# A graph layer with a routed network: x loaded in two layouts, a rewritten scalar chain, and a second layer taken by halves

**Profile.** The page is one execution under the profiler, slowest core; times in us unless marked ns, Lnnn a source line. Parts: engine busy times, 40 slices in busy tenths (PEclk is TensorE's granted clock), DMA queues, the critical chain, the costliest instruction groups (busy, mean ns, idle before and its releaser), DMA issues.

```text
span 374.8 us, 6901 instructions
## 1 busy us (share of the span) xinstructions
PE 332.5 (89%) x1767; PEld 260.6 (70%) x1767; DVE 272.2 (73%) x683; ACT 236.5 (63%) x547; POOL 80.5 (21%) x130
## 2 busy tenths in 40 slices
PE   0970089999999999999999999998599999999996
PEld 0860054468688687786877868843499999999995
DVE  0898877247998889988889898946646666666671
ACT  1585185259787795886968959446355565556553
POOL 3000000001343212032120320221522433433310
PEclk9996579999999999999999999999989999999999
DMA  5999919899999999999999999440001111111111
GB/s 159 368 414 424 413 21 289 308 314 333 403 327 337 414 361 369 402 334 411 371 383 366 369 403 342 161 169 0 0 21 25 30 28 25 25 28 28 24 25 30
DMA packets 32549, 86.69 MB, mean 231 GB/s; under 512 B 14480, under 2 KB 14992, under 8 KB 30864
## 3 DMA queue, kind: packets, MB, share of 16 engines
q1 hardware_dynamic: 31408, 82.77, 60.5%
q0 software_dynamic: 1120, 3.67, 2.8%
HBM read 82.24 MB, written 4.19 MB: 231 GB/s over the span
## 4 chain that ended last, share of the span: by engine, by line
PE 80%; DVE 9%; issue 3%; ACT 3%; POOL 2%; DMA 1%; SPq 1%; POOLq 0%; DVEq 0%; ACTq 0%
PE banks L1127 22%; PE banks L1091 11%; PE banks L1093 11%; PE banks L1092 11%; PE banks L1070 7%; PE banks L1079 6%; PE banks L1138 5%; DMA xm<-x 1%; POOL ga L429 1%; DVE sc L739 1%; PE banks L996 1%; PE banks L1048 1%; PE banks L1114 1%; ACT adj_hi L525 1%; DVE adj_lo L836 1%
## 5 line engine op out<-in xcount | busy, mean ns | idle before, releaser
L836 DVE TENSOR_TENSOR adj_lo<-raw,adj_hi 128x1024 fp32r<-128x1024 f32 x98 | 116.6, 1228 | 30.2 <-ACT adj_hi L525 28.3
L525 ACT ACTIVATE adj_hi<-raw 128x1024 fp32r<-128x1024 f32 x98 | 102.5, 1065 | 40.9 <-DMA raw<-adj_t 28.3
L617 ACT ACTIVATE work<-banks,f_w 128x128 f32<-128x128 f32 x160 | 58.8, 368 | 45.5 <-PE banks L1127 36.3
L1091 PE MATMUL banks<-adj_hi,xt_hi 128*128 128x512 f32 x196 | 80.5, 411 | 0.4 <-DVE adj_lo L836 0.4
L1093 PE MATMUL banks<-adj_hi,xt_lo 128*128 128x512 f32 x196 | 76.5, 390 | 0.0
L1092 PE MATMUL banks<-adj_lo,xt_hi 128*128 128x512 f32 x196 | 76.3, 389 | 0.0
L940 DVE TENSOR_TENSOR f_w<-weff,ws 128x1028 f32<-128x1028 f32 x40 | 49.2, 1235 | 28.4 <-ACT work L617 27.9
L461 POOL COPY f_h<-raw 128x128 f32 x80 | 37.0, 492 | 62.1 <-PE banks L1127 56.4
L1127 PE MATMUL banks<-work,f_w 128*128 128x128 f32 x320 | 46.7, 290 | 0.9 <-ACT work L617 0.5
L1127 PE MATMUL banks<-f_h,f_w 128*128 128x128 f32 x320 | 43.2, 279 | 3.1 <-POOL f_h L461 3.1
L1127 PEld LDWEIGHTS banks<-work,f_w 128*128 128x128 f32 x320 | 39.1, 192 | 8.3 <-ACT work L617 8.3
(11 more groups left out here) (186 smaller groups left out, 351.0 us busy)
## 6 DMA issues: line engine op xcount, KB each, us to landing
raw<-adj_t SPq DMA_DIRECT2D x112, 512.0 KB, 6.4
weff<-wr_t SPq DMA_DIRECT2D x4, 2056.0 KB, 27.2
raw<-adj_t SPq DMA_DIRECT2D x8, 1024.0 KB, 8.2
out_t<-rl SPq DMA_DIRECT2D x80, 32.0 KB, 1.4
xr<-x POOLq DMA_DIRECT2D x8, 256.0 KB, 7.4
xm<-x SPq DMA_DIRECT2D x4, 512.0 KB, 6.8
x2t_dram<-x2t_out POOLq DMA_DIRECT2D x6, 256.0 KB, 6.8
x2t<-x2t_dram SPq DMA_DIRECT2D x1, 1536.0 KB, 6.8
```

The lines of the kernel that those rows point to most:

```text
L525: nc.scalar.activation(adj_hi[:, part_of(par, h), :], unit[h % RING], ACT.Copy).then_inc(hi_made, 1)
L617: nc.scalar.activation(dst[:, k * P:(k + 1) * P], bank[first + k][:, 0:P], ACT.Relu, bias=weights[:, at:at + 1]).then_inc(made, 1)
L836: V.tensor_tensor(adj_lo[:, at, :], unit[h % RING], adj_hi[:, at, :].bitcast(F32), ALU.subtract).then_inc(lo_made, 1)
L1091: T.matmul(bank[par][:, :], xt_hi[:, t, :], hi, start=(t == 0), stop=False)
```

**Timings so far.**

| what | value |
|---|---|
| median of the timed runs | 378.17 us |
| profiled execution, its own time | 376.28 us |
| its span in the trace | 374.8 us |
| busy: TensorE / VectorE / ScalarE / GpSimd | 332.5 / 272.2 / 236.5 / 80.5 us |
| mean granted TensorE clock | 0.966 |
| HBM read / written | 82.24 / 4.19 MB |
| chain that ended last | PE 80%, DVE 9%, issue 3%, ACT 3%, POOL 2% |

**Reference program.**

```python
# x (4096,128), adj (4096,4096), layernorm without gain
def gnn(x):                                   # hyperbolic layer, curvature 1
    h = proj(mobius_matvec(weight, x))        # x @ W.T, then tanh(|mx|/|x| * artanh(|x|)) * mx/|mx|
    h = proj(mobius_add(h, proj(expmap0(bias))))
    s = adj @ logmap0(h)                      # logmap0: artanh(|h|) * h/|h|
    h = proj(expmap0(s))
    return proj(expmap0(relu(logmap0(h))))
def ffn(x):                                   # 64 groups of 64 tokens, each group routed to one of 16 experts
    h = relu(x @ Wi.T + bi)                   # 256 wide
    for l in range(2):
        h = relu(h @ Ws[l].T + bs[l] + h @ Wr[l, route].T + br[l, route] + h)
    return h @ Wo.T + bo
x = x + gnn(layernorm(x))
x = x + ffn(layernorm(x))
```

**Change tried.** x is also passed in transposed and loaded in four parts, each behind the same part of x; the TensorE transposes and their copies go, and ScalarE makes all squares. On VectorE the statistics come first, and the scalar chain is rewritten: small instructions that do not depend on a link are issued beside it. The routing tables move behind the gains, into block 0, and so do their small matmuls. The warming matmuls (6 in place of 9) are issued after the second artanh is asked for. After block 7 its rows are transposed into two banks, for VectorE and ScalarE; its layer Wi goes by halves of its tokens; the first two weight sums are moved. In the slots the second layer takes the halves of its input in the outer loop.

```diff
...
+H0_PARTS = 2 * BLOCKS + 2
+H0_ON_DVE = (0, 1, 2, 3, 4, 14, 16)
...
+        mx_pair = [pairs[n][:, :, 0:2 * (D + 1)].rearrange("p a (t d) -> p a t d", t=2) for n in range(3)]
...
+        def h0_at(n):
+            if n < KH * (BLOCKS - 1):
+                return n % KH, slice(n // KH * ROWS, (n // KH + 1) * ROWS)
+            j = (n - KH * (BLOCKS - 1)) // KH
+            return n % KH, slice(N - ROWS + j * ROWS // 2, N - ROWS // 2 + j * ROWS // 2)
...
-            sp.dma_start(r_int[:, 0:GROUPS], route.rearrange("(a n) -> a n", a=1).to_broadcast([GROUPS, GROUPS])).then_inc(route_loaded, 16)
-            sp.dma_start(r_int[:, GROUPS:GROUPS + 1], route.rearrange("(n a) -> n a", a=1)).then_inc(route_loaded, 16)
             sp.dma_start(w_sb, w).then_inc(w_loaded, 16)
             sp.dma_start(b_col[:, :], bias.rearrange("(p a) -> p a", a=1)).then_inc(w_loaded, 16)
             for n in range(4):
                 sp.dma_start(xm[:, n * 8:(n + 1) * 8, :],
                              x.rearrange("(p t) d -> p t d", p=P)[:, n * 8:(n + 1) * 8, :]).then_inc(x_loaded[n], 16)
+                sp.dma_start(xt_in[:, n * 8:(n + 1) * 8, :], x_t[:, n * 8:(n + 1) * 8, :]).then_inc(xt_loaded[n], 16)
+            sp.dma_start(r_int[:, 0:GROUPS], route.rearrange("(a n) -> a n", a=1).to_broadcast([GROUPS, GROUPS])).then_inc(route_loaded, 16)
+            sp.dma_start(r_int[:, GROUPS:GROUPS + 1], route.rearrange("(n a) -> n a", a=1)).then_inc(route_loaded, 16)
...
-            def copy_x(g):
-                act.wait_ge(x_in_psum, g + 1)
-                if g >= 2:
-                    act.wait_ge(mx_in_psum, g - 1)
-                nc.scalar.activation(work[:, g % 2, :], bank[g % 2], ACT.Copy).then_inc(x_turned, 1)
-            copy_x(0)
             for g in range(QUADS):
-                if g + 1 < QUADS:
-                    copy_x(g + 1)
                 act.wait_ge(mx_in_psum, g + 1)
-                mx = mx_pair[g % 2]
+                mx = mx_pair[g % 3]
                 act.wait_ge(stats_made, 4 * g + 4)
                 nc.scalar.activation(xm[:, 4 * g:4 * g + 4, :].rearrange("p (a t) d -> p a t d", a=2), mx[:, :, :, 0:D],
                                      ACT.Copy).then_inc(mx_copied, 1)
                 nc.scalar.activation(row[18][:, 4 * g:4 * g + 4].rearrange("p (a t) -> p a t", a=2), mx[:, :, :, D],
                                      ACT.Copy).then_inc(mx_copied, 1)
-                if g >= SQUARES_ON_ACT:
-                    if g >= SQUARES_ON_ACT + 2:
-                        act.wait_ge(squares_summed, g - SQUARES_ON_ACT - 1)
-                    nc.scalar.activation(sq[:, g % 2, :].rearrange("p (a t d) -> p a t d", a=2, t=2), mx[:, :, :, 0:D],
-                                         ACT.Square).then_inc(mx_squared, 1)
-                    continue
+                if g >= 2:
+                    act.wait_ge(mx_squared, g - 1)
...
             support(BLOCKS - 1, 1)
-            squares(BLOCKS - 1, 1, work[:, 0, :])
-            relu_squares(BLOCKS - 1, work[:, 0, :])
+            act.wait_ge(last_rows, 2)
+            act.wait_ge(norms_asked, BLOCKS - 1)
+            for q in range(TILES):
+                ins = nc.scalar.activation(sq[:, 0, q * D:(q + 1) * D], bank[3][:, q * D:(q + 1) * D], ACT.Square,
+                                           accum_out=ga[:, 0, q:q + 1])
+            ins.then_inc(rows_squared, 1)
...
+            act.wait_ge(ln_turned, BLOCKS)
+            nc.scalar.activation(xnt[:, N - ROWS:N - ROWS // 2], bank[4][:, 0:ROWS // 2], ACT.Copy).then_inc(xnt_copied, 1)
...
+            def link(ins):
+                chain[0] += 1
+                ins.then_inc(dve_step, 1)
+                next(beside[0], None)
+                dve.wait_ge(dve_step, chain[0])
...
+            for t in range(KT):
+                stats(t)
...
+            def inverse_root(dst, src, width):
+                ti, tf = tmp_i[:, 0:width], tmp_f[:, 0:width]
+                link(V.tensor_scalar(ti, src.bitcast(I32), 1, None, ALU.logical_shift_right))
+                link(V.tensor_scalar(dst.bitcast(I32), ti, -1.0, float(0x5F3759DF), ALU.mult, ALU.add))
+                for _ in range(3):
+                    link(V.tensor_tensor(tf, dst, dst, ALU.mult))
+                    link(stt(tf, tf, -0.5, src, ALU.mult, ALU.mult))
+                    link(stt(dst, tf, 1.5, dst, ALU.add, ALU.mult))
...
+            def series(ask):
+                V.tensor_scalar(row[11], row[10], 0.25, None, ALU.is_ge)
+                V.tensor_scalar(row[0], row[10], 0.25, None, ALU.is_lt)
+                link(V.tensor_tensor(row[1], row[10], row[10], ALU.mult))
+                link(V.tensor_scalar(row[5], row[1], ATANH_SERIES[0], None, ALU.mult))
                 for c in ATANH_SERIES[1:]:
-                    link(stt(row[17], row[17], c, row[16], ALU.add, ALU.mult))
-                link(stt(row[17], row[17], 1.0, row[10], ALU.add, ALU.mult))
-                meanwhile()
+                    link(stt(row[5], row[5], c, row[1], ALU.add, ALU.mult))
+                link(stt(row[5], row[5], 1.0, row[10], ALU.add, ALU.mult))
+                link(V.tensor_tensor(row[5], row[5], row[0], ALU.mult))
+            def logarithms(ask):
                 dve.wait_ge(fn_done, ask)
-                link(V.tensor_tensor(row[12], row[12], row[13], ALU.subtract))
-                link(stt(row[12], row[12], 0.5, row[17], ALU.mult, ALU.subtract))
-                link(V.tensor_tensor(row[12], row[12], row[11], ALU.mult))
-                link(V.tensor_tensor(o, row[12], row[17], ALU.add))
-            def rows_of(first, count):
-                return sc[:, first:first + count, :].rearrange("p a t -> p (a t)")
-            def sum_squares(g):
-                dve.wait_ge(mx_squared, g + 1)
-                V.tensor_reduce(row[3][:, 4 * g:4 * g + 4], sq[:, g % 2, :].rearrange("p (t d) -> p t d", d=D),
-                                AX_X, ALU.add).then_inc(squares_summed, 1)
+                V.tensor_tensor(row[12], row[12], row[13], ALU.subtract)
+                yield
...
+            dve.wait_ge(mx_squared, QUADS)
             link(V.tensor_scalar(row[2], row[3], MIN_SQ, None, ALU.max))
-            inverse_root(row[6], row[2], KT, link)
-            V.tensor_tensor(row[19], row[19], row[5], ALU.mult)
+            def first_artanh():
+                for _ in range(6):
+                    yield
+                yield from logarithms(2)
+                V.tensor_tensor(row[19], row[5], row[12], ALU.add)
+                yield
+                yield
+                V.tensor_tensor(row[19], row[19], row[24], ALU.mult)
+                yield
+            beside[0] = first_artanh()
+            inverse_root(row[6], row[2], KT)
...
+            beside[0] = denominators()
+            inverse_root(row[8], row[4], KT)
+            V.tensor_tensor(row[24], row[8], row[16], ALU.mult)
             link(V.tensor_tensor(row[6], row[4], row[8], ALU.mult))
-            link(V.tensor_scalar(row[19], row[6], MAX_NORM, None, ALU.min))
-            artanh(row[19], row[19], 5)
-            link(V.tensor_tensor(row[19], row[19], row[8], ALU.mult))
-            link(stt(row[21], row[21], fac, row[19], ALU.mult, ALU.mult))
+            link(V.tensor_tensor(row[6], row[6], row[17], ALU.mult))
+            V.tensor_scalar(row[10], row[6], MAX_NORM, None, ALU.min).then_inc(fn_asked, 1)
+            dve.wait_ge(fn_asked, 3)
+            def second_artanh():
+                V.tensor_tensor(row[20], row[20], row[24], ALU.mult)
+                yield
+                V.tensor_tensor(row[21], row[21], row[24], ALU.mult)
+                for _ in range(4):
+                    yield
+                yield from logarithms(5)
+            beside[0] = second_artanh()
+            series(5)
+            link(V.tensor_tensor(row[19], row[5], row[12], ALU.add))
+            V.tensor_tensor(row[21], row[21], row[19], ALU.mult)
             V.tensor_tensor(row[20], row[20], row[19], ALU.mult).then_inc(gains_ready, 1)
...
+            def known(ins):
+                met[0] += 1
+                ins.then_inc(meta_step, 1)
+            def tables():
+                dve.wait_ge(route_loaded, 32)
+                known(V.tensor_copy(r_f[:, :], r_int[:, :]))
+                yield
...
+                    next(beside[0], None)
...
+            dve.wait_ge(last_rows, 1)
+            V.tensor_scalar(work[:, 0, :], bank[1], 0.0, None, ALU.max).then_inc(relu_made, 1)
+            dve.wait_ge(relu_made, BLOCKS)
+            for q in range(TILES):
+                rows = work[:, 0, q * D:(q + 1) * D]
+                ins = V.scalar_tensor_tensor(out=rl[:, q * D:(q + 1) * D], in0=rows, scalar=1.0, in1=rows,
+                                             op0=ALU.mult, op1=ALU.mult, accum_out=ga[:, 1, q:q + 1])
+            ins.then_inc(relu_squared, 1)
             post(BLOCKS - 1, 1, 0)
-            for n in range(2, 5):
-                h0_half(n)
+            for n in range(5):
```

(293 more changed lines are left out.)

131 lines of the change are left out of this document (32 added, 99 removed).

**Predicted.** It took TensorE to bound 60 to 228 us (busy 167.63 of 168) and a VectorE chain the start. 378.2 - 11 (start) - 2.5 (between last block and slots) was given as about 364.5, taken as 364 us, range 360 to 369.

**Effect.** Change in run time: -5.9%.

The changed kernel takes 355.75 us (median of 4 runs, 354.34 to 356.76) against 377.93 us: ratio 0.941, 95% interval 0.937 to 0.946.

A forecast was written before the change was run, and what follows sets the result against it.

The forecast's parts named there:

- the slots as running without a gap: In the slots: one takes 2.05 + 0.45 us without a gap, instructions left as they are, so no gain expected.
- the first tanh at 28 us: At the start: the tanh request comes at 28 us, 8 earlier than 36.43.
- ScalarE's squares setting the pace: At the start: eight quads of copy and four accumulated squares on ScalarE, about 1.85 us, set the first part.
- 11 us net: At the start: gains 10 us earlier, warming about 3 more, less half clock, table matmuls and data waits; net 11 us.
- the 3 us forecast: At the start: warming matmuls run beside the chain, which gives about 3 us more.
- the 1 us allowed for half clock: At the start: about 1 us of half clock set against the gain.
- Up to 1 us of waiting for data: At the start: up to 1 us lost, since 2 MB more go ahead of the adjacency and expert weights.
- 0.5 us of small matmuls: At the start: 0.5 us of table matmuls set against the gain.
- the forecast sum: Between the last block and the slots: norms, last rows and gather together give net 2 to 3 us.
- the norms and of finishing the last rows by halves: Between last block and slots: norms about 1 us sooner, last rows finished about 1 us sooner on two engines.
- the gather: Between last block and slots: it ran against four weight sums, released TensorE at 268.65 us, and becomes shorter.
- The way to slower: Long stretch: if transfers set its pace, early start is lost and 2 MB cost 6 us, about 382 us; slower 0.03.

**Why the forecast had the direction and missed the size.**

**The main cause was missed: a bubble in every slot.** The forecast read the slots as running without a gap and expected nothing there: it said that the change leaves those instructions as they are, although the change reorders the second layer in them. They gave 11.8 of the 22 us, and 10.3 of these come from a wait that returned in every slot. Before the change TensorE waited in the slots for the relu of the second half of the first layer's output, 0.2 us in 16 of 16 slots of the traced stretch. With the second layer by halves of its input put alone into the kernel before, it took 366.53 us against 378.55 us, and a slot went from 2.51 to 2.23 us. With the changed kernel's order of matmuls kept but both halves awaited first, it took 364.87 to 368.60 us in three runs and 370.61 us in a fourth, against 355.75 us, and the slot was 2.51 us again. The chain is short: the first layer's last matmul ends, ScalarE's relu of that half takes 0.37 us, and the output layer that fills the time lasts 0.45 us. The weight load stood still for 0.2 us, and the second layer's first matmul began together with it, where after the change the load runs 0.1 us ahead, beside the output layer's last matmuls. So 0.28 us of the slot were open. After the change the second half of the input is needed about 0.45 us later (half of the layer's 0.89 us), and the wait is gone.

The other 1.6 us of the 11.8 were saved in the opening of the slots, where the kernel before ran at a granted clock of 0.50 to 0.68 for 4 us and the changed kernel at 1.00. The forecast had no term for this either. With the second layer by halves alone the opening took 8.3 us, and with both halves awaited in the changed kernel 8.2 us, both again at about half clock for some microseconds; that is one traced execution each, so what keeps the clock up there is not shown.

**How it could be missed.** The chain of waits listed "2.05 us, x16" for the two layers with 0.01 us of issue around them, and TensorE was 39.82 of 40 us busy between 300 and 340 us, since the last matmuls' modelled ends cover the gap. The weight load of the same stretch was 36.77 of 40 us busy, and 40.00 of 40 us after the change. The profile's page before had the row too: the second layer's weight load with 8.3 us of idle time ended by ScalarE, which is 0.2 us for each of 40 slots.

```profile
L1127 PEld LDWEIGHTS banks<-work,f_w 128*128 128x128 f32 x320 | 39.1, 192 | 8.3 <-ACT work L617 8.3
```

The Trainium skill ("Perfetto Trace Analysis", section Identifying the Most-Contended Engine) says that the busy share of matmuls is not a good measure of how near TensorE is to its limit, because pipelined instructions look smaller in the trace, and that the busy share of the weight load is one of two measures to use instead. This case's trace agrees on the measure: in the same stretch of the kernel before, the weight load was busy 92% of the time while the slots held 11% of bubble (0.28 of 2.51 us). It differs on the direction: the matmuls looked larger, busy 99.6% of the time.

**The start was right in kind and 3 us too large.** The forecast put the first tanh at 28 us with ScalarE's squares setting the pace, the gains at 38 to 39, and 11 us net. The tanh was asked for at 29.8 us and the gains were ready at 39.5, 8.9 us sooner than before. ScalarE did not set the pace: a quad took it 1.5 us in place of the 1.85 counted, and its eight quads were done by 24.4 us. What came last was the fourth part of x, at 16.41 us, and mean and variance start only after it. Before, the four parts of x were issued by 4.9 us and landed at most 8.0 us later. Now each part shares the transfers with its transposed copy; that this is what delayed it is argued and not tested, as no run leaves the copy out. The warming did its part: beside the chain it gave the 3 us forecast, the product started 12.0 us sooner, and in the profiled execution it ran at a granted clock of 1.00 from 41 us on, so the 1 us allowed for half clock was not paid there. The other three runs have lower mean clocks and took 0.8 to 2.4 us longer; where they lost it is not known.

**The lead was partly given back to the transfer queue.** Up to 1 us of waiting for data and 0.5 us of small matmuls for the routing tables were allowed for. The adjacency unit asked for at 42.58 us landed 13.01 us later, behind the expert weights, whose loads were issued from 20.4 to 22.2 us and took up to 32.1 us to land. With one of these loads, 2 MB, moved behind block 0 the units landed in 4.8 us and the kernel took 353.09 us. The 12.0 us of lead became 8.0 in block 0. The matmul rows name 2.39 us of waiting and 0.65 us of small matmuls and leave 0.9 us open. The rows of the weight load fill most of this: its loads start 0.43 us apart in this product, and against that spacing the wait puts the work back by 2.65 us and the two groups of small matmuls by 0.40 and 0.64 us, 3.7 us in all. As in the slots, the matmul rows showed less idle time than there was.

**The stretch between blocks and slots came out at the forecast sum, but not by its terms.** Forecast 2 to 3 us, measured 2.0; about 1 us each was expected of the norms and of finishing the last rows by halves, with the rest from the gather. The norms come 1.5 us sooner, but VectorE takes up GpSimd's result on them 2.6 us after it is there, behind five copies for the layer Wi that took 4.18 us, and the last rows are begun only 0.3 us sooner. The gather gave most: its first two copies on GpSimd took 0.26 us each where before they took 0.60 and 1.28 us beside a weight sum of VectorE, and the first slot starts 1.32 us after the last rows are begun, in place of 3.08. That the sum held is in part luck. The whole sum is also slightly off as written: 378.2 - 11 - 2.5 is 364.7 and not 364.5.

**The way to slower did not happen.** The forecast's rival was that the transfers and not TensorE set the pace of the blocks; then the early start would have been returned in full. It was not: after block 0 the lead of 8.04 us (first split product at 71.43 us against 79.47) was still 8.04 us at the end of the last block.

**What to carry to other kernels.**

In a software pipeline look for the small wait that returns in every step, and look for it in the rows of the weight load, since the matmul rows covered it here: 0.28 us in 40 slots was worth more than a start stage of 50 us rewritten (8.0 us). Where a layer waits for the second half of what it contracts over, put that dimension in the outer loop, so that the first half hides the hand-over. And when a stage starts sooner, ask what its data queue up behind: a load that is needed last may stand in front of one that is now needed first.

**What was not expected.**

What is needed first stood behind what is needed later. The seven units issued between 42 and 56 us took 11.7 us each (median) to land at 415 GB/s in all, against 4.8 us with 2 MB less ahead of them.

The clock at the start of block 0 differs between executions of nearly the same work. After six warming matmuls the product ran at a granted clock of 1.00 from 41 us on in the changed kernel, and at 0.50 (1.2 GHz) until between 44 and 46 us in the kernel with one load moved, although both warmed for 2.9 us and paused 0.8 us. That is worth 2 us of one profiled execution (12.55 against 10.54 us for the first 12 tiles). It does not look like a property of the edit: the four runs of the changed kernel have mean clocks of 0.966 to 0.976, and the four with one load moved 0.970 to 0.975.
